# A two-layer transformer with experts: dense part reordered, gathers in data order, stacks later, constant products in waits

## What was changed

- Layer 0, batch 0: the pieces for batch 1's stacks begin two half units later and stand closer together; VectorE's copies of layer 1's modulation (`mt`) come behind batch 1's rotation (`rope`), with banks of their own.
- TensorE multiplies constants in three places: 26 products at the kernel's start, 20 before block 0's first transpose, 40 behind block 1's.
- Dense part: the routing job `rk` is cut into five (`rk`, `r2` to `r5`) over tiles 3 to 5, the slot product `sl` moves behind tile 6's `xd`, `xT`, `rt` and `oh` move, `sb` moves to tile 6.
- The down A and down weights (`wda1`, `wd1`) are loaded on GpSimd's queue at the end of attention instead of SyncE's in tiles 0 and 2; the down B weights (`wdb1`) go to another buffer and are loaded behind tile 5's `bu` instead of behind the last `sB`.
- The last `bu` eviction has the adapter rows' buffer, and a store semaphore of its own.
- The first blocks' gathers are issued block by block instead of kind by kind.
- The low part of the down weights is computed in seven instructions instead of two.

```diff
+WARM = (26, 20, 40)
 ...
             steps = [[("stq", 0, 0)], [("stq", 0, 1)],
                      [("stk", 0, i) for i in range(nk)], [("stq", 1, 0)],
                      [("stq", 1, 1), 0], [("stk", 1, i) for i in range(nk)],
                      [1, 2], [3], [4, 5], [6], [7, 8], [9], [10, 11], [], ["mT"], []]
+            if (L, b) == (0, 0):
+                steps = [[], [], [("stq", 0, 0)], [("stq", 0, 1), ("stk", 0, 0)], [("stq", 1, 0), 0], [("stq", 1, 1), 1],
+                         [("stk", 1, 0), 2], [3], [4, 5], [6], [7, 8], [9], [10, 11], [], ["mT"], []]
 ...
         tile(0, [("op", L, 3), ("rt", L, 2)], [("sB", 0)], [("ln", L, FFN, 3)])
-        tile(1, [("xT", L, FFN, 3)], [("rt", L, 3), ("sB", 1)], [("hs1", 2)])
-        tile(2, [("oh",)], [("rk",), ("sB", 2)], [("sA", 0)])
-        tile(3, [], [("sB", 3), ("sA", 1)], [("sl",), ("hs1", 3)])
-        tile(4, [("sA", 2)], [("sB", 4), ("sA", 3)], [("sA", 4)])
-        tile(5, [("sA", 5)], [("sB", 5), ("sA", 6)], [("sD",)])
-        tile(6, [("sB", 6)], [])
-        tile(7, [("sB", 7)], [("sb",)])
+        tile(1, [], [("xT", L, FFN, 3), ("sB", 1)], [("hs1", 2)])
+        tile(2, [("rt", L, 3)], [("sB", 2)], [("oh",), ("sA", 0)])
+        tile(3, [("rk",)], [("sB", 3), ("sA", 1)], [("r2",), ("hs1", 3)])
+        tile(4, [("r3",), ("sA", 2)], [("sB", 4), ("sA", 3)], [("r4",), ("sA", 4)])
+        tile(5, [("r5",), ("sA", 5)], [("sB", 5), ("sA", 6)], [("sD",)])
+        tile(6, [("sl",)], [("sB", 6), ("sb",)])
+        tile(7, [("sB", 7)], [])
         job("bu", 6, banks=pair())
         job("bu", 7, banks=pair())
 ...
+        job("warm", 0, banks=[6])
         inputs(0)
         gate_product(0)
         up_product(0)
         inputs(1)
+        job("warm", 1, banks=[4])
 ...
-    for half in range(2):
-        job("mt", 1, half)
     for j in range(TB):
         for kind in ("rope", "copies"):
             job(kind, 0, 1, j, banks=[])
+    for half in range(2):
+        job("mt", 1, half, banks=[6 + half])
 ...
-        wdb1 = wb1[:, :, :].rearrange("p q n -> p (q n)")[:, 0:E // 2 * D].rearrange("p (e d) -> p e d", d=D)
+        wdb1 = up_rows4[:, P:ROWU].rearrange("p (e d) -> p e d", d=D)
 ...
         def base_buffer_free(eng, kind, t):
             n = base_no[kind, t]
+            if (kind, t) == ("bu", NT - 1):
+                eng.wait_ge(xrows_stored, 16 * NT)
+                return last_rows.rearrange("p (q n) -> p q n", q=2)
 ...
-                if t == 0:
-                    load("wda1", wda1)
-                if t == 2:
-                    load("wd1", wd1)
 ...
-            sp.wait_ge(wblo_ready, 2 * E)
-            load("wdb1", wdb1)
 ...
+            def warm(bank, columns, count):
+                for _ in range(count):
+                    ins = mm(bank[:, 0:columns.shape[1]], columns[:, 0:P], columns, start=True, stop=True)
+                return ins
+
+            pe.wait_ge(rows_zeroed, 1)
+            warm(pt[:, 7, :], mwide[:, :, :].rearrange("p a b -> p (a b)"), WARM[0])
 ...
+                elif kind == "warm":
+                    i, = key
+                    last = warm(pb, small["slots"][:, 0:2 * P], WARM[i + 1])
 ...
                 elif kind == "op":
                     inverse_std(step_of(*key[:1], ATT, key[1]) + B)
+                    if key == (1, B - 1):
+                        gp.dma_start(wda1, dram["wda1"]).then_inc(loaded["wda1"], 16)
+                        gp.dma_start(wd1, dram["wd1"]).then_inc(loaded["wd1"], 16)
 ...
+                elif kind == "bu" and key[0] == 5:
+                    after_pe(pool, kind, key)
+                    gp.dma_start(wdb1, dram["wdb1"]).then_inc(loaded["wdb1"], 16)
                 elif kind == "xt" and key[0] == 0:
                     pool.wait_ge(index_ready, 1)
                     pool.wait_ge(xrows_stored, 16 * NT)
-                    for i in range(4):
+                    for i in range(2):
                         gather_lora(i)
+                    for t in range(NT):
+                        base_stored(pool, "bg", t)
+                    gather_base(0, 0)
                     for i in range(2):
                         twice(i)
-                    for t in range(NT):
-                        base_stored(pool, "bg", t)
-                    for i in range(3):
-                        gather_base(i, 0)
                     for t in range(NT):
                         base_stored(pool, "bu", t)
                     pool.wait_ge(gates_stored, 16 * B)
                     after_pe(pool, "bu", (NT - 1,))
-                    for i in range(4):
-                        gather_base(i, 1)
-                    for i in (2, 3):
-                        twice(i)
+                    gather_base(0, 1)
+                    gather_lora(2)
+                    for g in range(2):
+                        gather_base(1, g)
+                    gather_lora(3)
+                    twice(2)
+                    for g in range(2):
+                        gather_base(2, g)
+                    twice(3)
+                    pool.wait_ge(dblo_ready, 2)
+                    gather_base(3, 1)
```

More of the change, by code:

```diff
@@ L222, in beside_dense @@
             for kind, *key in todo:
-                job(kind, *key, banks=[] if kind in ("ln", "hs1", "sB", "sA", "sD", "sb", "oh") else None)
+                job(kind, *key, banks=[] if kind in ("ln", "hs1", "sB", "sA", "sD", "oh", "r2", "r3", "r4", "r5", "sb") else None)
         def tile(t, *then):
@@ L456, in build @@
         before[n] = {owner[k] for k in banks if k in owner and owner[k] != count_as}
-        for k in banks:
+        for k in banks if kind != "warm" else ():
             owner[k] = count_as
@@ L599, in build @@
         down_wide = [down_high, down_low]
+        last_rows = xst[:, :, :, :].rearrange("p e g r -> p (e g r)")[:, 0:I1]
         gate_row = [gate_rows[:, 0, :], gate_rows[:, 1, :], gate_rows2[:, :]]
@@ L728, in build @@
         t_ready, thi_ready = sem("t_ready"), sem("thi_ready")
-        wide_ready = sem("wide_ready")
+        wide_ready, last_stored = sem("wide_ready"), sem("last_stored")
         silu1, h_ready = sem("silu1_ready"), sem("h_ready")
@@ L778, in base_stored @@
             n = base_no[kind, t]
+            if (kind, t) == ("bu", NT - 1):
+                eng.wait_ge(last_stored, 16)
+                return
             eng.wait_ge(brows_stored[n % 2], 16 * (n // 2 + 1))
@@ L819, in store_base @@
                 n = base_no[kind, t]
+                if (kind, t) == ("bu", NT - 1):
+                    sp.dma_start(base_rows[g][t * P:(t + 1) * P, 0:I1], last_rows).then_inc(last_stored, 16)
+                    return
                 sp.dma_start(base_rows[g][t * P:(t + 1) * P, 0:I1], bst[:, n % 2, :]).then_inc(brows_stored[n % 2], 16)
@@ L1709, in _ @@
                     link(vec.tensor_reduce(slot_no, pair_pos[:, :, :, :].rearrange("p t k e -> p (t k) e"), AX, ALU.add))
+                elif kind == "r2":
                     link(vec.tensor_tensor(reach[:, :, :], slot_no.unsqueeze(2).broadcast_to((P, 2 * NT, NBLK + 1)),
@@ L1714, in _ @@
                     link(vec.scalar_tensor_tensor(slot_in, slot_blk, -float(P), slot_no, ALU.mult, ALU.add))
+                elif kind == "r3":
                     for n in range(2 * NT):
                         vec.tensor_scalar(pair_slot[:, n, :], slot_iota, slot_in[:, n:n + 1], None, ALU.is_equal)
+                elif kind == "r4":
                     dve.wait_ge(picked_ready, 2)
@@ L1721, in _ @@
                                       ALU.mult).then_inc(pairs_ready, 1)
+                elif kind == "r5":
                     link(vec.tensor_tensor(below[:, :, :], first_at.unsqueeze(1).broadcast_to((P, NBLK, E)),
@@ L1918, in _ @@
                     pool.wait_ge(wdhi_ready, 1)
[L1919 to L1922, removed]
+                    for c in range(IC1):
+                        ins = gp.tensor_tensor(down_low[:, c, R1:R1 + D], wd1[:, c, :],
+                                               down_high[:, c, R1:R1 + D].bitcast(F32), ALU.subtract)
+                        if c < IC1 - 1:
+                            link(ins)
+                    ins.then_inc(wdlo_ready, 1)
+                elif kind == "bu" and key[0] == 5:
+                    after_pe(pool, kind, key)
+                    gp.dma_start(wdb1, dram["wdb1"]).then_inc(loaded["wdb1"], 16)
                 elif kind == "xt" and key[0] == 0:
```

## What the kernel has to compute

```python
def layer(x, c):                          # twice, with other weights
    sa, ca, ga, sb, cb, gb = split(silu(c) @ wmod)     # modulation
    h = layernorm(x) * (1 + ca) + sa
    x = x + ga * attention(h)             # 16 heads of 16, rotary, causal
    h = layernorm(x) * (1 + cb) + sb
    return x + gb * ffn(h)

def ffn_of_layer_1(x):                    # 8 experts, 2 for each token
    bids = sigmoid(x @ conf_W.T + conf_b) * expert_wealth
    top, sel = top_k(bids, 2)
    routing = softmax(top)
    base_g, base_u = x @ base_gate, x @ base_up        # 896 columns each
    for e in range(8):
        g = base_g + x @ gate_A[e] @ gate_B[e] * 0.25  # rank 64
        u = base_u + x @ up_A[e] @ up_B[e] * 0.25
        h = silu(g) * u
        oe = h @ base_down + h @ down_A[e] @ down_B[e] * 0.25
        out += sum(routing * (sel == e)) * oe
    return out
```

## The kernel as it stood

| what | value |
|---|---|
| time, median of 3 runs (us) | 736.94 (736.37 to 738.36) |
| the profiled execution's own time, span (us) | 736.46, 734.7 |
| TensorE matmul busy | 655.0 us, 89% |
| VectorE busy | 515.6 us, 70% |
| ScalarE busy | 349.4 us, 48% |
| GpSimd busy | 290.6 us, 40% |
| mean granted TensorE clock | 0.963 |
| HBM read, written | 52.02 MB, 17.84 MB |

### Profiler output for the unedited kernel

How to read it: one execution, slowest core, us unless ns; L and a number is a source line. 1 busy time by engine, 2 the same in 40 slices (tenths; PEclk the granted TensorE clock), 3 DMA queues, 4 the chain that set the end, 5 groups by cost and what they waited for, 6 DMA issues and landing times.

```text
span 734.7 us, 12465 instructions
## 1 busy us (share of the span) xinstructions
PE 655.0 (89%) x4410; PEld 558.1 (76%) x4410; DVE 515.6 (70%) x980; ACT 349.4 (48%) x597; POOL 290.6 (40%) x353
## 2 busy tenths in 40 slices
PE   4959999989999899999899999987892799999992
PEld 2448888878888768788787888776781699999992
DVE  3778887787665676578686776749552688888881
ACT  2333534354554445635546553336371555656651
POOL 5231210015444356334422430001156377777752
PEclk9979999999999999999999999989896799999997
DMA  8552000000000000000700000084765567777743
GB/s 285 147 242 118 1 1 2 1 1 1 1 1 1 0 1 1 1 1 1 273 1 15 2 15 16 1 290 143 258 236 200 176 182 195 192 197 195 201 115 79
DMA packets 23261, 69.61 MB, mean 95 GB/s; under 512 B 3918, under 2 KB 9438, under 8 KB 22674
## 3 DMA queue, kind: packets, MB, share of 16 engines
q1 hardware_dynamic: 14002, 40.18, 15.8%
q0 software_dynamic: 9200, 28.65, 14.5%
HBM read 52.02 MB, written 17.84 MB: 95 GB/s over the span
## 4 chain that ended last, share of the span: by engine, by line
PE 41%; DVE 15%; DMA 3%; issue 3%; ACT 2%; POOL 1%; POOLq 0%; DVEq 0%; SPq 0%; ACTq 0%
PE psum L1172 10%; PE psum L1073 4%; DVE gate_up L1771 3%; PE psum L1112 3%; PE psum L1036 3%; PE psum L1148 3%; PE psum L1090 2%; PE psum L963 2%; PE psum L1103 2%; DVE hidden_split L1787 1%; PE psum L972 1%; PE psum L1038 1%; PE psum L1024 1%; PE psum L1021 1%; PE psum L991 1%
## 5 line engine op out<-in xcount | busy, mean ns | idle before, releaser
L1073 PE MATMUL psum<-hT_split,wgu_split 128*128 128x512 f32 x408 | 101.4, 398 | 1.6 <-issue 1.3
L1200 ACT ACTIVATE arena<-psum 96x1024 bf16<-96x1024 bf16 (+5 forms) x96 | 67.9, 738 | 54.2 <-PE psum L963 31.4
L1278 ACT ACTIVATE arena<-psum 128x768 f32<-128x768 f32 x64 | 51.7, 808 | 78.9 <-PE psum L1024 78.9
L1073 PEld LDWEIGHTS psum<-hT_split,wgu_split 128*128 128x128 f32 x408 | 74.8, 188 | 17.5 <-issue 2.4
L1036 PE MATMUL psum<-arena 128*128 128x256 f32 x256 | 78.6, 389 | 1.6 <-ACT arena L1278 1.6
L1897 POOL TENSOR_TENSOR wgu_split<-expert_weights,wgu_split 128x512 fp32r<-128x512 f32 (+1 forms) x34 | 43.7, 1288 | 89.9 <-ACT wgu_split L1314 89.9
L1172 PE MATMUL psum<-down_wide_high,hidden_split 128*128 128x320 f32 x322 | 75.7, 322 | 0.0
L1565 DVE RECIPROCAL arena<-psum 64x256 f32<-64x256 f32 x32 | 56.3, 1759 | 15.7 <-PE psum L1038 15.0
L1544 DVE TENSOR_REDUCE arena<-psum 128x2 f32<-128x512 f32 (+1 forms) x96 | 60.9, 679 | 6.3 <-PE psum L991 5.8
L1090 PE MATMUL psum<-wd_split,hidden_split 128*128 128x256 f32 (+1 forms) x408 | 59.6, 296 | 1.0 <-DVE hidden_split L1664 1.0
L1090 PEld LDWEIGHTS psum<-wd_split,hidden_split 128*128 128x128 f32 (+1 forms) x408 | 53.1, 191 | 2.8 <-issue 2.0
(11 more groups left out here) (209 smaller groups left out, 1560.0 us busy)
## 6 DMA issues: line engine op xcount, KB each, us to landing
expert_weights<-in_wgu SPq DMA_DIRECT2D x1, 4224.0 KB, 13.0
lora_rows_dram<-lora_rows_out SPq DMA_DIRECT2D x8, 512.0 KB, 5.3
lora_b<-in_wb SPq DMA_DIRECT2D x8, 448.0 KB, 4.5
gate_rows_dram<-base_rows_out SPq DMA_DIRECT2D x8, 448.0 KB, 4.9
up_rows_dram<-base_rows_out SPq DMA_DIRECT2D x8, 448.0 KB, 3.0
expert_weights<-in_wmod SPq DMA_DIRECT2D x6, 512.0 KB, 7.0
expert_weights<-in_wd SPq DMA_DIRECT2D x1, 2176.0 KB, 18.3
expert_weights<-in_wbase SPq DMA_DIRECT2D x1, 1792.0 KB, 9.2
```

Of the source, the lines that this page charges most:

```text
L1073: last = mm(pb, wgs[:, n % 2, w, c, int(kind == "u"), :], hTs[:, d, c, :], start=t == 0, stop=t == len(terms) - 1)
L1200: nc.scalar.activation(dst, src, ACT.Copy).then_inc(done[kind], 1)
```

## Forecast, written ahead of the run

TensorE was taken to bound the start and most of the dense part, then evictions, stores and gathers before the expert blocks; 1.8 + 6 + 8.5 + 7 - 3 + 2 = 22 us, 736.9 to 715, range 706 to 725.

## Measured

New time over old: 0.9734, so faster.

| | before | after |
|---|---|---|
| time, median of 4 runs each (us) | 737.02 (736.37 to 738.36) | 717.11 (717.02 to 719.17) |
| the profiled execution's own time, span (us) | 736.46, 734.7 | 717.06, 715.3 |
| TensorE busy | 655.0 us, 89% | 660.2 us, 92% |
| mean granted TensorE clock | 0.963 | 0.983 |

The ratio is 0.9734 (0.9712 to 0.9756): 2.7% less, near the forecast of 715. TensorE is busy 5.2 us longer, and 11.5 us of what it does are the constant products (4.18, 2.36 and 5.00 us for the groups of 26, 20 and 40).

What follows compares the result with a forecast made beforehand.

Steps and rivals of the forecast that it cites:

- Constants at the start: Kernel start: 26 constant products fit into the wait for the weights and speed the first modulation products; about 1.8 us saved.
- Stacks two half units later, behind a rotation that no longer waits for the modulation copies: Attention, 40 to 60 us: reordering VectorE's work and asking for batch 1's stacks later gives back some 6 of 7.5 us.
- Dense part: Routing work on VectorE in four pieces between evictions: 7 us of TensorE's wait, plus about 1.5 us of slow matmuls.
- the early load of the down weights would delay the first stores: Dense part's start: 2.7 MB of loads delay stores, block 1's rows come late, all gains eaten: 740 us; slower 0.03.
- Last up evictions, freed from the split of the down B weights: Tail: with the load in tile 5, the last two up evictions go earlier; 7 us gained.
- ScalarE's split of the down weights behind the slot product: Tile 6: the split waits for the slot product, so the adapter product's eviction and store come some 2 us later.
- Gathers in the order of their data: First expert blocks: block 1's rows are asked for behind block 0's; 1 us lost.
- Constants before the blocks: Before block 0: constant products save about 2 us of slow matmuls.

## Afterwards

### Why the prediction was nearly right, and where it was not

The main cause of the 19.9 us (737.02 to 717.11, ratio 0.9734) is not one edit: the change empties separate waits, one behind the other in time, and their gains add. By stretches of the two profiled executions, 4.15 us came up to the end of attention, 6.6 in the dense part, 8.1 between the dense part and block 0's up sum and 0.9 in the first blocks. The largest were shown by undoing them alone. Between the dense part and the expert blocks two edits count: the early load of the down B weights, which frees the last two evictions of up rows from that split (undone alone, the stretch grew from 13.0 to 19.3 us and the kernel took 723.8 us), and the gathers issued block by block (undone alone, 17.5 us and 721.5 us). Undone together they gave 24.2 us and 728.4 us. In the dense part, the routing in one piece and its neighbours at their old places brought TensorE's wait of 7.62 us for an eviction back, and 724.3 us.

Point by point:

- **Constants at the start: 1.8 us forecast, 1.5 found.** The first modulation products ran in 1.88 us instead of 3.57, and batch 0's first unit of attention began 1.50 us earlier (40.43 and 38.93). With these constants it began between 38.4 and 39.1 us in five profiled executions and at 40.98 in a sixth; without any, in an otherwise changed kernel, at 41.87. The Trainium skill, "TensorE: Matmul & The Clock Gate", section "Part 1: The HAM clock gate (the "warmup" mystery)", gives an array that was idle 1.2 GHz and a busy one 2.4 GHz. The trace of the changed kernel agrees, with the same four products nearly twice as fast behind the constants; in one of six executions they were not (3.33 us).
- **Stacks two half units later, behind a rotation that no longer waits for the modulation copies: 6 us forecast, 2.65 found. This is the gain that was oversized most.** TensorE's one wait of 7.46 us for batch 1's rotated parts became two of 2.44 and 0.90, so the mechanism was right, but it took away only part of the wait: counted from batch 0's first unit the rotated parts came 3.0 us earlier, and the work moved ahead of the stacks filled only some of the rest. From the first unit's start to the eighth's TensorE's idle time fell from 7.7 to 4.2 us, while it was busy 26.5 us instead of 25.6 with nearly the same products. The granted clock from 40 to 60 us rose only from 0.74 to 0.83, a mix of its two levels (1.2 and 2.4 GHz). The second unit began 9.76 us earlier than before, the third, now behind the stacks, 5.52, the eighth 4.19. With the old order put back alone the kernel took 720.6 us, some 4.0 us (uncertain by 3) above the change.
- **Dense part: 8.5 us forecast, 6.6 found.** VectorE works through its list in order, and the eviction that TensorE waited for stood behind the routing; cut in five, the routing lets evictions between. With the pieces together again the wait was 7.62 us, as before. The four waits of TensorE in this part that the profile shows sum to 6.4 us after the change, two to 10.7 before, and it was busy 2.3 us less. So beside the 7.62 us another 2.1 went that the prediction did not name (the wait ahead of the last batch's transposes, 3.05 us and 0.93), and new waits of 5.5 us came, the longest of 3.82 at the routing's own product. The prediction feared that the early load of the down weights would delay the first stores. No run shows a cost of it: a store of 10.75 us leads to the wait of 3.82, but the same store took 10.1 us before the change without that wait, and with the routing in one piece and the early load kept the dense part took 79.15 us, where the kernel before took 79.02. The size itself varies: in five other executions with the routing cut the dense part took 69.7 to 72.4 us (72.43 in the one read above), so the gain lies between 6.6 and 9.3.
- **Last up evictions, freed from the split of the down B weights: 7 us forecast, 6.3 found**, by the late load put back alone.
- **ScalarE's split of the down weights behind the slot product: 2 us lost forecast, 2.7 found at the eviction; how much of it reached the end is open.** Tile 6's adapter product ended at 528.35 and its eviction began at 531.05, behind a split of 1.71 us that began at 529.44. In the changed kernel the last up evictions follow the last dense product within 0.6 us all the same, but the chain to block 0's adapter rows goes through that eviction and its store of 5.12 us. With both other edits of the tail undone the stretch took 24.2 us where the kernel before had 21.1. There the load of the down B weights was issued 0.6 us ahead of the end of the last dense product, in the kernel before 1.8 us ahead, so some 1.2 us of delay reached it; and the last up store took 8.5 us instead of 5.65.
- **Gathers in the order of their data: 1 us lost forecast, 4.4 us gained. This step had the wrong sign.** It looked at block 1, whose rows come behind block 0's. But in the old order the chain runs through block 0's up rows, as three blocks' gate gathers are issued ahead of them. With the early store these rows were asked for at 552.07, 3.8 us after the store had landed (issued at 543.93, 4.3 us), and took 6.55 us to arrive; VectorE waited 4.43 us for them. In the changed kernel it did not wait for them. So the order is worth 4.4 us with the store early (17.5 and 13.0 us for the stretch). With the store late it is worth 4.9 by the stretch (24.2 and 19.3), but only 2.7 by the times (ratios 0.9878 and 0.9842, uncertain by some 3 us): there the gate gathers ran beside the store, which took 8.5 us in one profiled execution, 2.6 without them, and 5.65 in the kernel before.
- **Constants before the blocks: 2 us forecast, 0.9 found, and not from the group that the forecast named.** The 20 products before block 0 ended 3.46 us ahead of its transposes, and these and the products behind them took 0.68 and 3.35 us, as in the kernel before (0.69 and 3.35), at a granted clock of 0.50. The 40 behind block 1's transposes made the transposes behind them run in 0.93 instead of 1.73 us, but last 5.00 us and end at 557.88, so block 0's transposes of `hidden`, whose data was there at 557.34, came 1.2 us late. Without any constants the stretch from block 0's up sum to block 2's gate sum took 11.01 us, with them 9.94, and the whole kernel 721.0 us.

So the total held partly by luck, because the misses cancelled. By stretches: up to the end of attention 7.8 us were forecast and 4.15 found, in the dense part 8.5 and 6.6, in the first blocks 2 and 0.9; between them, in the tail, 4 (7 less 3) were forecast and 8.1 found, as the order of the gathers gained where a loss was forecast. The forecast terms sum to 22.3, and the spans differ by 19.4.

Open: what sets the wait at the routing's product (1.6 to 3.8 us in the executions with the routing cut), what the early load of the down weights is worth, and why the same store took 8.5 us in one kernel and 5.65 in another.

### What to carry to other kernels

Gathers belong in the order in which their data is wanted: those issued early for later blocks cost some 4.4 us here by standing ahead in the queue. A long job on an in-order engine can be cut at the places where a buffer comes free, and its cost is read from the hole on the engine that waits, not from its own busy time. Take the worth of a removed wait from the next waits behind it: of 7.46 us, 3.3 came back as two new waits, and the gain was 2.65. Constant products ahead of a wait have to reach what they are meant for: here 20 that ended 3.46 us too early changed nothing, 26 that ended 1.83 us before the first products halved their time.

### What the runs showed of the hardware that was not expected

**The speed behind the same constants differs from execution to execution.** In five of six profiled executions with the 26 constants at the start the first four products took 1.88 to 2.25 us, behind waits of at most 1.83 us. In the sixth (the old order of the stacks put back; the start's code is the same) they took 3.33 us, nearly the 3.57 of the kernel without constants:

```profile
7.63 3.33 PE L952 MATMUL psum<-expert_weights,silu_cT 128*4 128x512 f32 x4 [2.12 <-DMA expert_weights<-in_wmod]
```

The 16 products after the next wait (1.2 to 1.7 us) took 3.26 us in three of these six executions and 4.95 us in the others. The kernel with the gathers issued kind by kind, which starts as the changed one does:

```profile
11.71 4.95 PE L981 MATMUL psum<-attention_weights,hT 128*128 128x320 f32 x16 [1.52 <-ACT hT L1240]
```

Two kernels without constants differ there too (3.26 us before the change, 5.75 in the changed kernel without constants). Later, long before the dense part, four of the eight executions, just those with slow 16 products, show a stretch at a lower clock that the others do not: with the gathers issued kind by kind the granted clock was 0.83 from 240 to 250 us, behind a wait of 0.96 us, and 1.00 in the changed kernel behind the same wait, with the same code up to there. From batch 0's eighth unit to the end of attention these four took 401.3 to 401.5 us, the others 399.8. So kernels that differ by 2 us are compared by several executions or by stretches.

**A store can slow with gathers beside it.** The 448 KB store of the last up rows took 2.6 us when the one gate gather issued ahead of it had landed, and 8.5 us with three in flight or issued beside it; in the kernel before, with three at the same place, it took 5.65. The Trainium skill, "DMA: Bandwidth & Descriptors", section "Queues, rings and completion order", says that each DMA engine takes turns between the queues for which it has work. The first two durations agree with such sharing; why the third is not nearer the second stays open.
